# Transposes ahead of two expert stages issued in pieces over eight banks; in the state-space layers the mean products move into the recurrence and five unread products stand in their place

## Chip, core and metric

The kernel runs on one core of one Trainium2 chip. The metric is the device time of one execution in microseconds (us), from start to end; lower is better. The engines are TensorE (PE in the profile), VectorE (DVE), ScalarE (ACT), GpSimd (POOL) and SyncE (SP, which only issues DMA here).

## What is computed

A small language-model tower over 4 sequences of 1024 tokens with 64 features, all in float32: a tokenizer (convolutions and a field over positions), an attention block, an expert block with 32 experts of which each token takes one, four state-space layers, and an expert block with 8 experts of which each token takes two. The change touches the last three:

```python
h = h + _L0_ffn_ref(_layernorm(h), ...)   # logits = xf @ router_w.T; argmax; relu(x W1[e]) W2[e]
for i in range(NLAYERS):                  # _L1_attn_ref, on layernorm(h)
    z = layer_norm(h) ; y = gelu(conv(z, K_i) + D_i*z) ; z1, z2 = split(Wout_i y + bout_i)
    h = z1*sigmoid(z2) + h
h = h + _L1_ffn_ref(_layernorm(h), ...)   # gate_logits = x @ Wg; top 2 of 8; softmax; experts
```

## The kernel before

Each engine has a program written out by hand, and semaphores are all that orders them. PSUM is one tile `ps` of eight banks, `ps[:, 0]` to `ps[:, 7]`.

**Way into the first expert stage.** DVE multiplies the centred tokens by the reciprocal deviation (L1841, four instructions into `xn`, one semaphore step behind the last). PE then transposes the 32 tiles of `xn` in eight groups of four (L1117), alternately into banks 0 and 1. DVE copies the even groups to `x96` (L1846), ACT the odd ones (L773), and group k waits until group k-2 has been copied. When all eight are copied, PE makes the router logits (eight products of 64x512), which DVE and ACT copy (L1849, L775), and PE turns them back (L1130).

**State-space layers.** `step(l)` is written once for each engine and run for l = 0, in a loop for 1 and 2, and for 3. Within a layer:

- DVE scales the tokens `uu` in four feature slices (`uu_ready`, L1947 and L1948).
- PE takes each slice to the modes of 16-token chunks: `to_modes(k)`, line L906, form `big 128*32`. Its stationary operand is `uu[:, :, 4 * g + q]`, and it issues four products of 32 columns side by side. `modes_turned(k)` transposes the result (L1213). ACT (L819, L826) and DVE (L1958, L1964) copy in between.
- DVE runs the recurrence over the chunks, `for i in range(1, 7)`, L1982 to L1986, and writes the states to `sbt` (L1991 to L1997). Meanwhile PE issues the products within the chunk (L1234, 64 of them in 16 groups `g`, again with `uu[:, :, 4 * g + q]` stationary), then waits for the states and issues `from_modes` (L1242).
- Then come the gelu on ACT, transposes, the gated product `z(u)`, and `turned_back(u)` (L1282), which adds the layer's centred output to the residual held in banks 4 to 7.
- Last comes `means()`: 16 products of two columns (L906, form `cf,work 128*128 128x2`) into bank 3, which give the mean of every token of this layer's output. DVE adds them to `sums` at the beginning of the next layer (L1969). `sums` is read after the last layer only (L2036).

**Way into the second expert stage.** DVE's product into `xn1` is one instruction of 128x2048 (L2053). Then DVE makes the selector `sel` and a bias row (L2056, L2057). The transposes (L1326) alternate banks 0 and 1 as above, copies are L2060 and L866. PE then makes the gate logits (L906, 65x512), turns them (L1341) and starts on the experts' first products `hidden(n)` (128x512), which ACT passes through Relu (L875). DVE finds the two largest logits meanwhile (L2068 to L2083). Between `hidden(5)` and `hidden(6)` ACT computes the exponential for the softmax (L881, with a load of its function table ahead of it).

In the trace each float32 product counts as two MATMUL records, a transpose as one.

Of the kernel before, what the change touches and what calls it, by code (L numbers as in the profile page):

```python
# [16 lines left out]
ALU = mybir.AluOpType  # L17
ACT = mybir.ActivationFunctionType
AX = mybir.AxisListType

P = 128
B, L, D = 4, 1024, 64
# [25 lines left out]
def tower_kernel(nc, a):  # L48
    ctx = ExitStack()
    with ctx:  # L50
# [260 lines left out]
        def past(i):  # L311

            return not isinstance(i, int) or i > 0
# [258 lines left out]
        def _(act):  # L572
# [198 lines left out]
            for k in range(4):  # L771
                act.wait_ge(s["x_ps"], 2 * k + 2)
                A(x96[0:64, 8 * k + 4:8 * k + 8, :], ps[0:64, 1, :], ACT.Copy).then_inc(s["x_out"], 1)  # L773
            act.wait_ge(s["lg_ps"], 3)
# [89 lines left out]
            for k in range(4):  # L864
                act.wait_ge(s["x_ps"], 8 + 2 * k + 2)
                A(x65[0:64, 8 * k + 4:8 * k + 8, :], ps[0:64, 1, :], ACT.Copy).then_inc(s["x_out"], 1)  # L866
            act.wait_ge(s["gates_ps"], 2)
# [36 lines left out]
        def _(pe):  # L904
            def mm(out, lhsT, rhs, start=True, stop=True):
                return pe.matmul(out, lhsT, rhs, start=start, stop=stop)  # L906
# [203 lines left out]
            pe.transpose(ps[0:64, 7, 0:E0], rwr, ident[0:32, 0:32]).then_inc(s["lg_ps"], 1)  # L1110
            pe.wait_ge(s["ln_out"], 3)
            for k in range(8):

                if k >= 2:
                    pe.wait_ge(s["x_out"] if k % 2 else s["rw_out"], k // 2 if k % 2 else k // 2 + 1)
                for t in range(4):
                    ins = pe.transpose(ps[0:64, k % 2, P * t:P * t + P], xn[:, 4 * k + t], ident)  # L1117
                ins.then_inc(s["x_ps"], 1)
# [69 lines left out]

            pe.wait_ge(s["ln_out"], 4)
            mm(ps[:, 0, 0:32], turn, lnw[:, 5]).then_inc(s["turn_ps"], 1)  # L1190
# [5 lines left out]

            def step(l, last=False):

                def to_modes(k):
# [21 lines left out]
                modes_turned(1)  # L1221
                if past(l):
                    pe.wait_ge(s["mean_out"], l)
                to_modes(3)
# [5 lines left out]
                pe.wait_ge(s["t0_in"], l * 16 + 16)  # L1230
                for g in range(16):
                    for q in range(4):

                        pe.matmul(ps[32 * q:32 * q + 32, g // 4, P * (g % 4):P * (g % 4) + P], uu[:, :, 4 * g + q],  # L1234
                                  back(t0[:, 4 * g + q, :]), start=g % 4 == 0, stop=False, skip_group_check=True)
# [49 lines left out]


                def means():
                    for u in range(4):
                        for g in range(4):
                            ins = mm(ps[:, 3, 8 * u + 2 * g:8 * u + 2 * g + 2], gl[:, u, P * g:P * g + P], meaning)  # L1290
                    ins.then_inc(s["mean_ps"], 1)

                pe.wait_ge(s["yt_out_a"], l * 2 + 1)
# [14 lines left out]
                for u in range(1, 4):  # L1308
                    turned_back(u)
                means()  # L1310
            step(0)
# [7 lines left out]

            pe.wait_ge(s["ln_out"], 5)  # L1320
            pe.wait_ge(s["us_out"], 2)
            for k in range(8):
                if k >= 2:
                    pe.wait_ge(s["x_out"] if k % 2 else s["rw_out"], 12 + k // 2 if k % 2 else 5 + k // 2)
                for t in range(4):
                    ins = pe.transpose(ps[0:64, k % 2, P * t:P * t + P], xn1[:, 4 * k + t], ident)  # L1326
                ins.then_inc(s["x_ps"], 1)
            pe.wait_ge(s["rw_out"], 9)
            pe.wait_ge(s["x_out"], 16)
            pe.wait_ge(s["mask_ready"], 3)  # L1330
            pe.wait_ge(s["s_in"], S4_IN + 16 * 7)

            for c in range(8):
                ins = mm(ps[32 * (c % 4):32 * (c % 4) + 32, 3 + c // 4, :], wg32,
                         x65[0:65, 4 * c:4 * c + 4, :].rearrange("p t q -> p (t q)"))
                if c % 4 == 3:
                    ins.then_inc(s["gates_ps"], 1)
            pe.wait_ge(s["lgt_out"], 4)
            for r in range(2):
                for b in range(B):  # L1340
                    ins = pe.transpose(ps[:, 5 + r, P * b:P * b + P], lgt1[:, r, P * b:P * b + P], ident)  # L1341
            ins.then_inc(s["gates_ps"], 1)
            def hidden(n):
# [6 lines left out]

            for n in range(12):
                hidden(n)
# [59 lines left out]
        def _(v):  # L1412
# [426 lines left out]
            rstd(5)  # L1839
            for b in range(B):  # L1840
                ins = TT(xn.rearrange("p (i b) d -> p i b d", b=B)[:, :, b, :], xc[:, 8 * b:8 * b + 8],  # L1841
                         bc(lnw[:, 4, 8 * b:8 * b + 8], D), ALU.mult)
            ins.then_inc(s["ln_out"], 1)
            for k in range(4):
                v.wait_ge(s["x_ps"], 2 * k + 1)
                TC(x96[0:64, 8 * k:8 * k + 4, :].rearrange("p t q -> p (t q)"), ps[0:64, 0, :])\  # L1846
                    .then_inc(s["rw_out"], 1)
# [89 lines left out]
            def step(l, last=False):  # L1937
# [28 lines left out]

                if past(l):
                    v.wait_ge(s["mean_ps"], l)
                    TT(sums, sums, ps[:, 3, 0:32], ALU.add).then_inc(s["mean_out"], 1)  # L1969
                modes_sbuf(1)  # L1970
# [7 lines left out]

                for i in range(1, 7):
                    last_s = xa[:, :, i - 1].rearrange("p r h b -> p r (h b)")  # L1980
                    xi = xa[:, :, i].rearrange("p r h b -> p r (h b)")
                    TT(m4[:, 0:2, 0:128], last_s, bcr(lax[:, 0], 2), ALU.mult)  # L1982
                    O(TT(m4[:, 2:4, 0:128], last_s, bcr(lax[:, 1], 2), ALU.mult))  # L1983
                    O(TT(xi, xi, m4[:, 0:2, 0:128], ALU.add))  # L1984
                    TT(xi[:, 0], xi[:, 0], m4[:, 3, 0:128], ALU.subtract)
                    O(TT(xi[:, 1], xi[:, 1], m4[:, 2, 0:128], ALU.add))  # L1986
# [38 lines left out]
                if not last:  # L2025
# [4 lines left out]
                    squared(l, 3, O)  # L2030
                else:
                    v.wait_ge(s["mean_ps"], l + 1)
                    O(TT(sums, sums, ps[:, 3, 0:32], ALU.add))
# [18 lines left out]
            rstd(11)  # L2052
            TT(xn1, xc4, bc(lnw[:, 4], D), ALU.mult).then_inc(s["ln_out"], 1)  # L2053
            v.wait_ge(s["s_in"], S4_IN + 16 * 7)
            v.wait_ge(s["cleared"], 4)
            TC(sel[0:24], bc(selr, P))  # L2056
            TT(wg32[64:65, 0:E1], bgx[64:65, 0], bgx[64:65, 1], ALU.add).then_inc(s["mask_ready"], 1)  # L2057
            for k in range(4):
                v.wait_ge(s["x_ps"], 8 + 2 * k + 1)
                TC(x65[0:64, 8 * k:8 * k + 4, :].rearrange("p t q -> p (t q)"), ps[0:64, 0, :])\  # L2060
                    .then_inc(s["rw_out"], 1)
# [91 lines left out]
```

## Time and profile before

| | |
|---|---|
| median of 3 runs | 1082.28 us (1079.4 to 1085.71) |
| the profiled execution | 1083.15 us, span of its instructions 1081.0 us |
| busy share of the span | PE 66%, DVE 75%, ACT 58%, POOL 1% |
| mean granted TensorE clock | 0.814 of 2.4 GHz |
| first expert stage, way in | about 600 to 613 us of the span |
| layers 0, 1, 2, 3 | to about 755, 814, 872 and 927 us |
| second expert stage, way in to exponential | about 944 to 965 us, then dense PE work to the end |

The busy shares are averages over stages with different limits. What a change in one place is worth is read from who waits for whom in that place. Times in the rows are microseconds from the start of the span. The granted clock is a share of 2.4 GHz: 1.00 is 2.4 GHz and 0.50 is 1.2 GHz.

### The profile page before, as it was taken

The page shows a single profiled execution, that of the slowest core. Times are in us where ns is not written, and L with a number is a line of the kernel's source. Part 1 is how long each engine was busy: PE and PEld are TensorE (multiplying, and loading weights), DVE is VectorE, ACT ScalarE, POOL GpSimd, SP SyncE. Part 2 cuts the span into 40 slices and gives each one's busy share as a digit, 9 for nine tenths or more (in the row PEclk, how much of TensorE's full clock was granted, in tenths as well). Part 3 has the DMA queues.
Part 4 walks back from the last instruction along what each step waited for, and adds up shares of the span by engine and source line. Part 5 has one row for each costly group of instructions (what it writes and reads, how often), then busy time and mean ns, then how long its engine had stood idle before and what let it go on. Part 6 is the DMA issues. An engine that isn't in the chain of part 4 may idle for free. (4 is left out here: it accounts for less than half of the span.)

```text
span 1081.0 us, 11979 instructions
## 1 busy us (share of the span) xinstructions
PE 711.6 (66%) x4639; PEld 367.6 (34%) x4639; DVE 814.5 (75%) x1123; ACT 622.8 (58%) x560; POOL 8.1 (1%) x12
## 2 busy tenths in 40 slices
PE   5521226669557576557699399448485766599998
PEld 2410112233223232223433243336455464343332
DVE  6789799799889989997545644796959696654445
ACT  5759499999999999996141142124142333153441
POOL 0000000000000000000000000000000002000000
PEclk9565568679878877878799789779787887789999
DMA  8886812323142232323200300949476541000000
GB/s 282 289 327 234 294 39 78 102 95 105 62 147 86 96 109 82 118 85 115 54 1 0 156 0 1 306 161 293 175 239 228 197 115 22 0 1 1 10 10 19
DMA packets 74265, 127.95 MB, mean 118 GB/s; under 512 B 24352, under 2 KB 58912, under 8 KB 70632
## 3 DMA queue, kind: packets, MB, share of 16 engines
q1 hardware_dynamic: 74216, 127.29, 35.2%
q8 instruction: 32, 0.52, 0.2%
q14 instruction: 17, 0.14, 0.0%
HBM read 92.26 MB, written 35.01 MB: 118 GB/s over the span
## 5 line engine op out<-in xcount | busy, mean ns | idle before, releaser
L906 PE MATMUL ps<-big 128*32 128x128 f32 (+8 forms) x1192 | 251.7, 481 | 15.8 <-DVE big L1948 8.2
L1661 DVE TENSOR_TENSOR big<-big 128x4096 f32<-128x4096 f32 x32 | 140.2, 4420 | 15.9 <-ACT big L681 10.1
L906 PEld LDWEIGHTS ps<-big 128*32 128x32 f32 (+7 forms) x1192 | 102.8, 174 | 145.1 <-issue 83.1
L674 ACT ACTIVATE big<-work,lnw,prm 128x1024 f32<-128x1024 f32 x128 | 146.7, 1228 | 0.4
L906 PE MATMUL ps<-big,amp 128*64 128x512 f32 x512 | 123.5, 638 | 0.0
L681 ACT ACTIVATE big<-big,cst 128x8192 f32<-128x8192 f32 x16 | 114.0, 7127 | 2.0 <-DVE big L1651 1.9
L906 PE MATMUL ps<-pos,cf 128*32 128x128 f32 x512 | 27.2, 345 | 118.1 <-ACT pos L690 117.8
L906 PE MATMUL ps<-work 128*64 128x512 f32 (+2 forms) x192 | 69.9, 685 | 48.8 <-DVE work L1455 28.9
L1648 DVE TENSOR_SCALAR big<-work,prm 128x1024 int32<-128x1024 f32 x128 | 94.0, 808 | 0.6
L875 ACT ACTIVATE big<-ps,big 128x512 f32<-128x512 f32 x64 | 43.7, 687 | 55.9 <-PE ps L906 55.3
L2115 DVE TENSOR_TENSOR big<-big,ps 128x512 f32<-128x512 f32 x64 | 42.8, 686 | 41.3 <-PE ps L906 41.3
L1651 DVE TENSOR_SCALAR big<-big 128x8192 int32<-128x8192 int32 x16 | 70.8, 4427 | 0.6
L906 PEld LDWEIGHTS ps<-big,amp 128*64 128x64 f32 x512 | 37.5, 149 | 77.6 <-issue 77.6
L1242 PE MATMUL ps<-big,pos 128*32 128x128 f32 x512 | 25.7, 374 | 55.7 <-DVE pos L1997 55.7
L983 PE MATMUL ps<-cst,pos 128*128 128x128 f32 x256 | 47.8, 348 | 20.6 <-DMA pos<-mode_tables_t 18.1
L836 ACT ACTIVATE pos<-ps 128x512 f32<-128x512 f32 x16 | 9.6, 597 | 89.0 <-PE ps L1242 89.0
L906 PEld LDWEIGHTS ps<-pos,cf 128*32 128x32 f32 x512 | 15.3, 132 | 126.9 <-ACT pos L690 122.4
L906 PEld LDWEIGHTS ps<-work 128*64 128x64 f32 (+2 forms) x192 | 21.1, 160 | 93.6 <-issue 62.6
L983 PEld LDWEIGHTS ps<-cst,pos 128*128 128x128 f32 x256 | 38.2, 180 | 37.5 <-DMA pos<-mode_tables_t 20.7
L1242 PEld LDWEIGHTS ps<-big,pos 128*32 128x32 f32 x512 | 21.2, 152 | 59.5 <-issue 53.0
L690 ACT ACTIVATE pos<-ps 128x1024 f32<-128x1024 f32 x32 | 32.2, 1008 | 9.8 <-PE ps L906 7.0
L1473 DVE TENSOR_TENSOR big<-big 128x2048 f32<-128x2048 f32 x16 | 36.3, 2286 | 0.3 <-DVE big L1595 0.2
(343 smaller groups left out, 1058.6 us busy)
## 6 DMA issues: line engine op xcount, KB each, us to landing
mode_tables_t<-big SPq DMA_DIRECT2D x16, 1024.0 KB, 5.4
pos<-mode_tables_t SPq DMA_DIRECT2D x32, 512.0 KB, 3.5
mode_tables<-pos SPq DMA_DIRECT2D x32, 512.0 KB, 2.6
big<-mode_tables_t SPq DMA_DIRECT2D x4, 4096.0 KB, 13.4
big<-mode_tables SPq DMA_DIRECT2D x4, 4096.0 KB, 12.2
big<-taps SPq DMA_DIRECT2D x4, 4096.0 KB, 26.9
pos<-rates_and_turns SPq DMA_DIRECT2D x16, 512.0 KB, 7.6
big<-rates_and_turns SPq DMA_DIRECT2D x4, 2048.0 KB, 13.7
```

Of the source, the lines that this page charges most:

```text
L674: ins = A(eb[p][:, j, sc], xq[:, j], ACT.Exp, scale=prm[:, b, st + j, 9 + sc:10 + sc], bias=lsw[:, sc:sc + 1])
L681: A(qb[p], qb[p], ACT.Sin, scale=TWO_PI, bias=n3pi).then_inc(par["s_done"][p], 1)
L690: A(pb.rearrange("p h t -> p (h t)"), ps[:, 4:6, :].rearrange("p a b -> p (a b)"), ACT.Copy).then_inc(s["p_out"], 1)
L875: A(hid(n), ps[:, n % 3, :], ACT.Relu, bias=b1e[:, e:e + 1]).then_inc(s["hid_out"], 1)
L906: return pe.matmul(out, lhsT, rhs, start=start, stop=stop)
L983: ins = pe.transpose(ps[:, 4 + q // 4, P * (q % 4):P * (q % 4) + P], vb[:, q, :], ident)
L1242: ins = pe.matmul(ps[32 * q:32 * q + 32, k, P * (g % 4):P * (g % 4) + P], sbt[:, 4 * g + q, :], back(pt[:, 4 * g + q, :]), start=False, st ...
L1473: TT(w, w, decays.broadcast_to([P, HCH, 2, N]), ALU.mult).then_inc(s["v_ready"], 1)
L1648: ins = TS(qi[p][:, w:w + L], xd[:, j], prm[:, b, st + j, 1 + sc:2 + sc], prm[:, b, st + j, 5 + sc:6 + sc], ALU.mult, ALU.add)
L1651: TS(qi[p], qi[p], (1 << MANT) - 1, ONE_BITS, ALU.bitwise_and, ALU.bitwise_or)\
L1661: TT(w, w, q, ALU.mult).then_inc(par["mul_done"][p], 1)
L2115: TT(w, w, ps[:, 3 + n % 2, :], ALU.mult).then_inc(s["hw_out"], 1)
```

## The change

It has three parts.

1. Both ways in. DVE's product is written in four pieces of eight tiles, with a semaphore step behind each. The transposes go to banks 0 to 7, one group a bank, so group k waits for its piece only. In the second stage `sel` and the bias row are made earlier, in the last layer. `hidden(0)` is issued ahead of the gate products and `hidden(1)` behind them.
2. In layers 1 to 3 the products for the means and DVE's add of them move into the recurrence: PE issues them behind 12 of the 16 groups of L1234 and waits for DVE's add, which stands at `i == 5`, ahead of the other four groups.
3. Where the means stood between two layers, PE issues five products of 128x512 that nothing reads.

```diff
@@ PE, first way in
-            pe.wait_ge(s["ln_out"], 3)
             for k in range(8):
-                if k >= 2:
-                    pe.wait_ge(s["x_out"] if k % 2 else s["rw_out"], k // 2 if k % 2 else k // 2 + 1)
+                if k % 2 == 0:
+                    pe.wait_ge(s["ln_out"], 3 + k // 2)
+                if k == 7:
+                    pe.wait_ge(s["rw_out"], 1)
                 for t in range(4):
-                    ins = pe.transpose(ps[0:64, k % 2, P * t:P * t + P], xn[:, 4 * k + t], ident)
+                    ins = pe.transpose(ps[0:64, k, P * t:P * t + P], xn[:, 4 * k + t], ident)
@@ PE, step(l)
+                if past(l):
+                    for i in range(5):
+                        mm(ps[:, 3, :], ident, cst[:, 0:512])
...
-                if past(l):
-                    pe.wait_ge(s["mean_out"], l)
                 to_modes(3)
...
                 for g in range(16):
+                    if g == 12 and past(l):
+                        means()
+                        pe.wait_ge(s["mean_out"], l)
...
-                means()
+                if last:
+                    means()
@@ PE, second way in
+            pe.wait_ge(s["mask_ready"], 3)
+            pe.wait_ge(s["s_in"], S4_IN + 16 * 7)
+            pe.wait_ge(s["rw_out"], 6)
+            hidden(0)
             pe.wait_ge(s["rw_out"], 9)
             pe.wait_ge(s["x_out"], 16)
...
+            hidden(1)
             pe.wait_ge(s["lgt_out"], 4)
@@ DVE, step(l)
-                if past(l):
-                    v.wait_ge(s["mean_ps"], l)
-                    TT(sums, sums, ps[:, 3, 0:32], ALU.add).then_inc(s["mean_out"], 1)
                 modes_sbuf(1)
...
                 for i in range(1, 7):
+                    if i == 5 and past(l):
+                        v.wait_ge(s["mean_ps"], l)
+                        TT(sums, sums, ps[:, 3, 0:32], ALU.add).then_inc(s["mean_out"], 1)
@@ DVE, second way in
-            TT(xn1, xc4, bc(lnw[:, 4], D), ALU.mult).then_inc(s["ln_out"], 1)
+            for r in range(4):
+                c = slice(8 * r, 8 * r + 8)
+                TT(xn1[:, c], xc4[:, c], bc(lnw[:, 4, c], D), ALU.mult).then_inc(s["ln_out"], 1)
```

PE's program around layer 3, before (line numbers of the kernel before): the means close layer 2, and L1234 has its 64 products in one row.

```order
L1282 MATMUL ps<-cf,work 128x128 x12
L906 MATMUL ps<-cf,work 128x2 x16
L1312 REGISTER_ALU
L1312 COMPARE_AND_BRANCH
L906 MATMUL ps<-big 32x128 x32
L1213 MATMUL ps<-cst,big 128x128 x4
...
L906 MATMUL ps<-big 32x128 x16
L1213 MATMUL ps<-cst,big 128x128 x8
L1234 MATMUL ps<-big 32x128 x64
L1242 MATMUL ps<-big,pos 32x128 x48
```

The same place in the changed kernel (its line numbers; L1295 is `turned_back`, L1225 `modes_turned`, L1247 the products within the chunk, L1255 `from_modes`):

```order
L1295 MATMUL ps<-cf,work 128x128 x12
L1319 REGISTER_ALU
L1319 COMPARE_AND_BRANCH
L906 MATMUL ps<-cst 128x512 x5
L906 MATMUL ps<-big 32x128 x32
L1225 MATMUL ps<-cst,big 128x128 x4
...
L1225 MATMUL ps<-cst,big 128x128 x8
L1247 MATMUL ps<-big 32x128 x48
L906 MATMUL ps<-cf,work 128x2 x16
L1247 MATMUL ps<-big 32x128 x16
L1255 MATMUL ps<-big,pos 32x128 x48
```

The five unread products stand ahead of the first two `to_modes`, and the 16 products of two columns stand between the 48th and the 49th product within the chunk.

PE's program on the second way in, before: all eight gate products stand between the transposes and the first `hidden` (128x512).

```order
L1326 MATMUL ps<-cst,big 64x128 x32
L906 MATMUL ps<-big 32x512 x8
L1341 MATMUL ps<-cst,big 128x128 x8
L906 MATMUL ps<-big 128x512 x12
L1359 MATMUL ps<-cst,big 24x128 x4
```

And in the changed kernel, where L1332 are the transposes, L1358 the turn of the logits, and L1368 the turn of the weights:

```order
L1332 MATMUL ps<-cst,big 64x128 x32
L906 MATMUL ps<-big 128x512
L906 MATMUL ps<-big 32x512 x8
L906 MATMUL ps<-big 128x512
L1358 MATMUL ps<-cst,big 128x128 x8
L906 MATMUL ps<-big 128x512 x10
L1368 MATMUL ps<-cst,big 24x128 x4
```

One `hidden` now stands ahead of the gate products and one behind them; ten are left behind L1358 instead of twelve.

## Rows read from the trace of the kernel before

**Rows 1.** The chain that ended last: start us, us, what.

```profile
881.96 1.30 DVE big L1982
...
885.91 0.42 DVE big L1982
...
887.69 0.42 DVE big L1982
...
953.56 1.96 PE ps L906 x16
...
963.17 1.28 ACT L881
...
989.90 29.79 PE ps L906 x91
```

**Rows 2.** Timeline, first way in and after: start, us, engine, line, operation, [idle before].

```profile
600.26 2.50 DVE L1841 TENSOR_TENSOR big<-big,lnw 128x512 f32<-128x512 f32 x4
602.82 6.37 PE L1117 MATMUL ps<-cst,big 128*64 128x128 f32 x32 [9.53 <-DVE big L1841]
609.22 0.59 ACT L773 ACTIVATE big<-ps 64x512 f32<-64x512 f32 x1 [0.72 <-PE ps L1117]
...
623.87 1.89 PE L1138 MATMUL ps<-cst,big 128*32 128x128 f32 x8 [0.63 <-DVE big L1867]
```

**Rows 3.** Timeline, end of layer 3 to the exponential.

```profile
927.15 0.19 DVE L2033 TENSOR_TENSOR lnw<-lnw,ps 128x32 f32<-128x32 f32 x1 [4.86 <-PE ps L906]
...
943.58 2.29 DVE L2053 TENSOR_TENSOR big<-work,lnw 128x2048 f32<-128x2048 f32 x1
945.92 6.90 PE L1326 MATMUL ps<-cst,big 128*64 128x128 f32 x32 [10.69 <-DVE big L2053]
952.87 0.59 ACT L866 ACTIVATE big<-ps 64x512 f32<-64x512 f32 x1 [0.72 <-PE ps L1326]
957.12 7.89 PE L906 MATMUL ps<-big 128*128 128x512 f32 x18
963.21 0.19 DVE L2083 TENSOR_TENSOR lnw<-lnw 128x32 f32<-128x32 f32 x1
```

**Rows 4.** Short stretches: length, busy PE, PEld, DVE, ACT, POOL, granted clock, DMA.

```profile
606.00:607.00 1.00, 1.00 (x7) 0.54 (x5) 0.44 (x1) 0.39 (x1) 0.00 (x0) 0.63 0.00 0
753.00:754.00 1.00, 0.56 (x5) 0.47 (x5) 0.84 (x3) 0.00 (x0) 0.00 (x0) 0.76 1.20 298
760.00:761.00 1.00, 1.00 (x32) 1.00 (x30) 0.97 (x3) 0.50 (x1) 0.00 (x0) 0.83 0.00 0
950.80:952.00 1.20, 1.20 (x8) 0.59 (x6) 0.59 (x1) 0.45 (x1) 0.00 (x0) 0.71 0.00 0
```

**Rows 5.** Timeline of PE, end of layer 0 and layer 1.

```profile
749.93 3.63 PE L906 MATMUL ps<-cf,work 128*128 128x2 f32 x32
755.10 3.71 PE L906 MATMUL ps<-big 128*32 128x128 f32 x64 [1.54 <-DVE big L1948]
765.43 4.06 PE L1234 MATMUL ps<-big 128*32 128x128 f32 x128 [0.76 <-ACT big L826]
782.62 3.64 PE L1242 MATMUL ps<-big,pos 128*32 128x128 f32 x64 [13.13 <-DVE pos L1997]
```

**Rows 6.** Timeline of DVE, layer 1.

```profile
757.84 0.69 DVE L1947 TENSOR_TENSOR big<-big,lnw 128x512 f32<-128x512 f32 x1
...
765.37 1.55 DVE L1982 TENSOR_TENSOR big<-big 128x256 f32<-128x256 f32 x1
...
770.04 0.42 DVE L1982 TENSOR_TENSOR big<-big 128x256 f32<-128x256 f32 x1
```

**Rows 7.** DVE's copies by line, layers 1 and 3: ns min/median/max, first and last start.

```profile
L1958 DVE COPY big<-ps x2: 691/1070/1449, 876.5 to 879.9; 128x512 f32<-128x512 f32 x2
L1964 DVE COPY big<-ps x4: 592/618/1053, 761.3 to 764.7; 64x448 f32<-64x448 f32 x4
L1964 DVE COPY big<-ps x4: 597/618/1217, 877.9 to 881.3; 64x448 f32<-64x448 f32 x4
```

More of the change, by code:

```diff
@@ L772, in _ @@
                 act.wait_ge(s["x_ps"], 2 * k + 2)
-                A(x96[0:64, 8 * k + 4:8 * k + 8, :], ps[0:64, 1, :], ACT.Copy).then_inc(s["x_out"], 1)
+                A(x96[0:64, 8 * k + 4:8 * k + 8, :], ps[0:64, 2 * k + 1, :], ACT.Copy).then_inc(s["x_out"], 1)
             act.wait_ge(s["lg_ps"], 3)
@@ L865, in _ @@
                 act.wait_ge(s["x_ps"], 8 + 2 * k + 2)
-                A(x65[0:64, 8 * k + 4:8 * k + 8, :], ps[0:64, 1, :], ACT.Copy).then_inc(s["x_out"], 1)
+                A(x65[0:64, 8 * k + 4:8 * k + 8, :], ps[0:64, 2 * k + 1, :], ACT.Copy).then_inc(s["x_out"], 1)
             act.wait_ge(s["gates_ps"], 2)
@@ L1187, in _ @@
             pe.wait_ge(s["lt_out"], 1)
-            pe.wait_ge(s["ln_out"], 4)
+            pe.wait_ge(s["ln_out"], 7)
             mm(ps[:, 0, 0:32], turn, lnw[:, 5]).then_inc(s["turn_ps"], 1)
@@ L1197, in step, with means @@
             def step(l, last=False):
+                def means():
+                    for u in range(4):
+                        for g in range(4):
+                            ins = mm(ps[:, 3, 8 * u + 2 * g:8 * u + 2 * g + 2], gl[:, u, P * g:P * g + P], meaning)
+                    ins.then_inc(s["mean_ps"], 1)
+                if past(l):
+                    for i in range(5):
+                        mm(ps[:, 3, :], ident, cst[:, 0:512])
                 def to_modes(k):
@@ L1284, in turned_back @@
                     ins.then_inc(s["gt_ps"], 1)
[L1287 to L1291, printed above, removed]
                 pe.wait_ge(s["yt_out_a"], l * 2 + 1)
@@ L1318, in _ @@
                     .then_inc(s["turn_ps"], 1)
-            pe.wait_ge(s["ln_out"], 5)
             pe.wait_ge(s["us_out"], 2)
             for k in range(8):
-                if k >= 2:
-                    pe.wait_ge(s["x_out"] if k % 2 else s["rw_out"], 12 + k // 2 if k % 2 else 5 + k // 2)
+                if k % 2 == 0:
+                    pe.wait_ge(s["ln_out"], 8 + k // 2)
                 for t in range(4):
-                    ins = pe.transpose(ps[0:64, k % 2, P * t:P * t + P], xn1[:, 4 * k + t], ident)
+                    ins = pe.transpose(ps[0:64, k, P * t:P * t + P], xn1[:, 4 * k + t], ident)
                 ins.then_inc(s["x_ps"], 1)
[L1328 to L1342, printed above, removed]
             def hidden(n):
@@ L1349, in hidden @@
                     .then_inc(s["hh_ps"], 1)
-            for n in range(12):
+            pe.wait_ge(s["mask_ready"], 3)
+            pe.wait_ge(s["s_in"], S4_IN + 16 * 7)
+            pe.wait_ge(s["rw_out"], 6)
+            hidden(0)
+            pe.wait_ge(s["rw_out"], 9)
+            pe.wait_ge(s["x_out"], 16)
+            for c in range(8):
+                ins = mm(ps[32 * (c % 4):32 * (c % 4) + 32, 3 + c // 4, :], wg32,
+                         x65[0:65, 4 * c:4 * c + 4, :].rearrange("p t q -> p (t q)"))
+                if c % 4 == 3:
+                    ins.then_inc(s["gates_ps"], 1)
+            hidden(1)
+            pe.wait_ge(s["lgt_out"], 4)
+            for r in range(2):
+                for b in range(B):
+                    ins = pe.transpose(ps[:, 5 + r, P * b:P * b + P], lgt1[:, r, P * b:P * b + P], ident)
+            ins.then_inc(s["gates_ps"], 1)
+            for n in range(2, 12):
                 hidden(n)
@@ L1839, in _ @@
             rstd(5)
[L1840 to L1843, printed above, removed]
+            for r in range(4):
+                TT(xn[:, 8 * r:8 * r + 8].rearrange("p (i b) d -> p i b d", b=B),
+                   xc.rearrange("p (b i) d -> p i b d", b=B)[:, 2 * r:2 * r + 2],
+                   lnw[:, 4].rearrange("p (b i a) -> p i b a", b=B, a=1)[:, 2 * r:2 * r + 2].broadcast_to([P, 2, B, D]),
+                   ALU.mult).then_inc(s["ln_out"], 1)
             for k in range(4):
                 v.wait_ge(s["x_ps"], 2 * k + 1)
-                TC(x96[0:64, 8 * k:8 * k + 4, :].rearrange("p t q -> p (t q)"), ps[0:64, 0, :])\
+                TC(x96[0:64, 8 * k:8 * k + 4, :].rearrange("p t q -> p (t q)"), ps[0:64, 2 * k, :])\
                     .then_inc(s["rw_out"], 1)
@@ L2031, in step @@
                 else:
+                    v.wait_ge(s["s_in"], S4_IN + 16 * 7)
+                    v.wait_ge(s["cleared"], 4)
+                    TC(sel[0:24], bc(selr, P))
+                    TT(wg32[64:65, 0:E1], bgx[64:65, 0], bgx[64:65, 1], ALU.add).then_inc(s["mask_ready"], 1)
                     v.wait_ge(s["mean_ps"], l + 1)
@@ L2052, in _ @@
             rstd(11)
-            TT(xn1, xc4, bc(lnw[:, 4], D), ALU.mult).then_inc(s["ln_out"], 1)
[L2054 to L2057, printed above, removed]
+            for r in range(4):
+                c = slice(8 * r, 8 * r + 8)
+                TT(xn1[:, c], xc4[:, c], bc(lnw[:, 4, c], D), ALU.mult).then_inc(s["ln_out"], 1)
             for k in range(4):
                 v.wait_ge(s["x_ps"], 8 + 2 * k + 1)
-                TC(x65[0:64, 8 * k:8 * k + 4, :].rearrange("p t q -> p (t q)"), ps[0:64, 0, :])\
+                TC(x65[0:64, 8 * k:8 * k + 4, :].rearrange("p t q -> p (t q)"), ps[0:64, 2 * k, :])\
                     .then_inc(s["rw_out"], 1)
```

## The prediction

> **What bounds the kernel now.** I read the chain that ended last first, then the timelines of PE and DVE where it passes through the changed places, then short slices for the granted clock. Three things are to be seen.
>
> On both ways into an expert stage the chain goes from DVE's product to PE and to the copies. In the first, DVE multiplies from 600.26 to 602.76, PE starts at 602.82 after 9.53 idle, and the last copy starts at 609.22 [rows 2]. In the second, the product ends at 945.87, PE starts at 945.92, the last copy starts at 952.87 and the gate products at 953.56 [rows 1, 3]. Both are on the path, and nothing runs beside them that could hide them. Behind 989.90 the chain is PE alone, 29.8 us in one piece [rows 1], so what is gained ahead of it is kept.
>
> In the layers the chain goes through DVE. The recurrence starts at once behind the copies [rows 1, 6], and PE idles 13.13 ahead of `from_modes` [rows 5]. PE's work between the means and `from_modes` has slack, DVE's has almost none.
>
> The clock falls between layers. At 753 to 754 the granted clock is 0.76 on the way from 1.00 to 0.50, while the 32 records of the means still run (749.93 to 753.56) [rows 4, 5]: products of two columns did not hold it. It rises at 606.7, 760.3 and 951.5 by the shares in the slices [rows 4], which is 3.9, 5.2 and 5.6 behind the starts of PE's work at 602.82, 755.10 and 945.92 [rows 2, 3, 5]. Their mean is 4.9.
>
> **First way in.** Four pieces in 2.50 us [rows 2]: the first ends about 0.68 behind 600.26, and PE starts at 601.0, 1.8 earlier. A transpose costs 0.21 at 1.2 GHz (eight in 1.89 with a tail that I estimate at 0.2 [rows 2]) and half of that at 2.4. With no wait for a bank and the rise 4.9 after the start, 23 are slow and 9 fast: 5.8 us. DVE finishes its pieces by then and has one copy left. The last copy starts at 601.0 + 5.8 + 0.3 = 607.1 instead of 609.22: **-2.1** (a rise after 3.9 gives -2.6, one after 5.6 gives -1.8). Writing the product in another order costs DVE nothing that I can see: the number of elements is the same.
>
> One rule speaks against it. The Trainium skill ("TensorE: Matmul & The Clock Gate", PE-mode transpose) says that transposes do not count as activity for the clock. The trace disagrees: between 602.82 and the rise at 606.7 PE did nothing but transposes [rows 2, 4]. By the rule all 32 would be slow, and this way would gain about 1.2 and the next about 0.7.
>
> **Second way in.** PE starts at 943.58 + 0.68 + 0.06 = 944.3, and by the same sum its transposes end at 950.1. The last copy runs from 950.4 to 951.0, and `hidden(0)`, two records of 0.44 (18 in 7.89 [rows 3]), ends at 951.0 too. So it lies in the wait for the copy, and the gate products start at 951.05 instead of 953.56: **-2.5** (-3.0 to -2.2). `hidden(1)` lies in the wait for the copied logits and may cost 0.1. Without that cover each would cost 0.9.
>
> Behind this, ACT finishes `hidden(5)` at 963.16 and then loads a table until 964.45 [rows 1]. DVE had its input ready at 963.40 [rows 3]. With two `hidden` done 1.7 earlier ACT is through before DVE, and the exponential follows DVE: **-1.0**. `sel` and the bias row (0.8 us of DVE) move into 4.86 us in which DVE waits for the means of the last layer [rows 3], at no cost. The ways in give -2.1 - 2.5 - 1.0 + 0.1 = **-5.5** (-4.9 to -6.6).
>
> **The five products.** They are ten records of 0.44, 4.4 us, and start where the means did, at about 750.0. The clock is 1.00 there. They end at 754.4, ahead of 755.10, when DVE's slice lets `to_modes` begin [rows 3, 5]. They cost PE nothing and should keep the clock high for the first two `to_modes`. That shortens PE there from 3.71 to about 2.5, but PE isn't what the chain waits for.
>
> I expect it to cost DVE. When the products with `uu` stationary run at 2.4 GHz, DVE's instructions beside them are long. DVE's copy L1958 takes 1449 ns beside `to_modes(2)` and 691 otherwise; L1964 takes 1053 and 1217 ns beside `to_modes(3)` and 592 to 618 otherwise [rows 7]. That is 0.76, 0.44 and 0.60 for a block of 16 products. At 1.2 GHz DVE's product at 757.84 takes its usual 0.69 [rows 6]. The first step of the recurrence, beside L1234, takes 4.67 in layer 1 (765.37 to 770.04) and 3.95 in layer 3, where the next step takes 1.78 [rows 1, 6]. So two more blocks at the high clock cost DVE 2 x 0.6 = +1.2 in a layer. These slices are DVE's own chain, so it is paid in full. Below, the cost could be nothing; above, at the rate of L1234 (2.9 in 4.06), it is 0.9 a block.
>
> **The means.** The first 48 products of L1234 end three quarters into 4.06, at 768.5, and the means take about 3.6 more, to 772.1 or, at the low clock, 773. DVE reaches `i == 5` after the slow step and three of 1.78: 770.04 + 5.3 = 775.4 [rows 5, 6]. So DVE doesn't wait. The add (0.2) moves from one place on DVE to another; I put +0.05 for that. The last 16 products run from 775.5, some 7 us behind the 48th. The clock should have fallen by then, as it did at 753.5 beside the same means. Slow, they take 2 us to 777.6; `from_modes` starts at 782.62 [rows 5], so 5 us of slack cover it. At 1.2 GHz they leave DVE alone, which gives back a quarter of what L1234 costs it: losses of 2.9 and 2.2, mean 2.5, so -0.63. If the cover were gone, a late add would hold `from_modes` microsecond for microsecond.
>
> A layer changes by 1.2 + 0.05 - 0.63 = +0.6, three layers by **+1.9**. The sum is -5.5 + 1.9 = **-3.6**. The profiled execution took 1083.15, and I expect 1079.5 for its like. Against the median of 1082.28 this is **1078.7**.
>
> **Rivals.** *DVE isn't slowed by the earlier blocks.* Then a layer gains 0.6, and the total is -5.5 - 1.8 = -7.3: 1075.0. For it speaks that the long instructions are mostly copies out of PSUM, and that no row shows L1947 or L1948 beside a fast `to_modes`. Against it, the first step of the recurrence touches only SBUF and is hit hardest [rows 6].
>
> The Trainium skill ("SBUF — State Buffer", SBUF: two separate sides) states just this case: only the port pair shared by GpSimd and VectorE contends, and PE never makes the others wait. The rows above disagree, as GpSimd has no work there. By it the time would be this rival's.
>
> *The unread products come too slow (slower than before).* If the clock fell ahead of them, their ten records would take twice 0.44, 8.8 us, to 758.8, and hold `to_modes`, and DVE behind it, by 3.7 in each of three layers. With -0.6 for the rest this is +9.3 - 5.5 = +3.8: 1086.1. It turns to a loss from 0.75 us a record. Against it, PE works without a break ahead of them.
>
> *The ways in give half.* If the rise of the clock comes late or the exponential waits for something else, -2.8 + 1.9 = -0.9: 1081.4.
>
> **How the numbers follow.** The forecast has 0.50, the first rival 0.27, the slower one 0.08, half gains 0.15. The forecast's own range is 1076.5 to 1081 (bounds of the ways in and of the blocks). To hold 8 in 10 the range takes in the first rival and the half gains and goes a little beyond them, since the three runs shown spread by 6 us: 1073.5 to 1083.5. Half a per cent, 5.4 us, is about what a measurement tells from no change. Faster by more takes most of the first rival and a fifth of the forecast with its noise: 0.38. Slower by more takes a part of the slow rival: 0.04. The rest, 0.58, is the same.
>
> **What would show it.** The last copy of the first way in starts about 7 us behind DVE's first piece, where it was 9; the gate products start 7.5 behind DVE's product, where it was 10. The table load ends before DVE's L2083. The granted clock is 1.00 from the five products to L1234. L1947 and L1948 are longer than 0.69 in layers 1 to 3, and the first step of the recurrence shorter than before. If DVE's instructions beside the first `to_modes` stay at 0.69, I am wrong in that step, and the kernel gains more. If PE idles nowhere between the unread products and `to_modes`, the slow rival holds.

## The result, and the profile after

The changed kernel takes 1074.91 us (median of 13 runs, 1069.62 to 1078.78), the kernel before on the same chip 1083.99 (13 runs, 1077.17 to 1086.47). The ratio is 0.9926, with a 95% interval of 0.9910 to 0.9943. By the ratio that is 8.0 us less (the two medians differ by 9.1), where 3.6 less was forecast. It is near what the first rival gives (-7.3), and that rival's cause shows too: DVE's instructions beside the fast `to_modes` are not slowed. But part of the number is luck. The ways in gave 1.4 more than their sum, most of it through a gain that no case had, and how much the layers gave the runs leave open.

The profiled execution of the changed kernel took 1069.62 us, 5.3 below its own median, so it flatters the change. I read it by stretches, and for each gain I ask whether it stands in the other profiles too. The stretches run from one event on the path to the next; each number is a difference of two starts.

| stretch, us | before | after | layers only | ways only | changed again |
|---|---|---|---|---|---|
| DVE's product, first way, to router logits | 9.70 | 8.01 | 9.70 | 8.00 | 7.97 |
| router logits to the layers | 89.12 | 87.90 | 89.10 | 87.87 | 87.87 |
| layers 0 to 3 | 228.07 | 221.20 | 221.26 | 225.09 | 225.03 |
| DVE's product, second way, to exponential | 20.89 | 16.86 | 20.89 | 16.65 | 16.66 |
| exponential to DVE's last instruction | 112.85 | 112.85 | | | |

"Layers only" is `e3` below, "ways only" `e2`, "changed again" `e5`. The gains of the ways in come back in every kernel that has both as changed and stores `uu` as before: -1.7, -1.2 and -4.0 (-3.5 to -4.2), together about -7. The layers don't repeat like that: they differ by 4 us here between two executions of the same kernel.

The first way in, in the timeline (start us, us, engine, line, operation, [idle before]), answers to [rows 2]:

```profile
600.52 2.50 DVE L1851 TENSOR_TENSOR big<-big,lnw 128x512 f32<-128x512 f32 x4
...
601.26 6.50 PE L1117 MATMUL ps<-cst,big 128*64 128x128 f32 x32 [7.72 <-DVE big L1851]
...
607.80 0.59 ACT L773 ACTIVATE big<-ps 64x512 f32<-64x512 f32 x1 [0.57 <-PE ps L1117]
...
608.53 1.92 PE L906 MATMUL ps<-big 64*32 64x512 f32 x16 [0.77 <-ACT big L773]
```

The last copy starts 7.28 behind DVE's first piece, where it was 8.96. PE starts 1.8 earlier, but its transposes take 6.50, not the 5.8 forecast.

The granted clock (columns: stretch, its length, busy PE, PEld, DVE, ACT, POOL, granted clock, DMA), to be read beside [rows 4]:

```profile
607.00:608.00 1.00, 0.76 (x7) 0.46 (x4) 0.64 (x1) 0.42 (x2) 0.00 (x0) 0.97 0.00 0
624.00:625.00 1.00, 1.00 (x5) 0.52 (x4) 0.87 (x2) 0.65 (x2) 0.00 (x0) 0.94 0.00 0
752.00:753.00 1.00, 0.97 (x31) 0.97 (x32) 0.86 (x2) 0.00 (x0) 0.00 (x0) 1.00 1.18 288
767.00:768.00 1.00, 1.00 (x9) 1.00 (x8) 0.93 (x4) 0.00 (x0) 0.00 (x0) 0.74 1.21 524
781.00:782.00 1.00, 0.67 (x20) 0.40 (x12) 0.96 (x3) 0.27 (x2) 0.00 (x0) 0.93 0.00 0
```

A share of 0.97 means a rise at 607.06, which is 5.8 behind PE's start. The clock is 1.00 at 752, beside the first `to_modes`, as predicted. It falls at about 767.5, beside the means, and rises again at 781.1. (The slice of 624 to 625 is read further down.)

PE in layer 1, beside [rows 5]:

```profile
746.85 4.46 PE L906 MATMUL ps<-cst 128*128 128x512 f32 x10
752.03 2.67 PE L906 MATMUL ps<-big 128*32 128x128 f32 x64 [0.72 <-DVE big L1959]
...
761.76 3.07 PE L1247 MATMUL ps<-big 128*32 128x128 f32 x96 [0.76 <-ACT big L826]
764.75 4.52 PE L906 MATMUL ps<-cf,work 128*128 128x2 f32 x32
771.00 2.02 PE L1247 MATMUL ps<-big 128*32 128x128 f32 x32 [1.72 <-DVE lnw L1990]
778.41 3.26 PE L1255 MATMUL ps<-big,pos 128*32 128x128 f32 x64 [5.40 <-DVE pos L2008]
```

The five products end at 751.3, ahead of `to_modes`, which runs at 2.4 GHz (2.67 where it was 3.71). The means end 1.5 before DVE's add, the last 16 products (32 records) are slow (2.02) and still end 5.4 before `from_modes`. All of that is as predicted. DVE and ACT beside it, with [rows 6, 7]:

```profile
755.60 0.69 DVE L1959 TENSOR_TENSOR big<-big,work 128x512 f32<-128x512 f32 x1
...
761.69 0.95 DVE L1993 TENSOR_TENSOR big<-big 128x256 f32<-128x256 f32 x1
...
765.41 0.42 DVE L1993 TENSOR_TENSOR big<-big 128x256 f32<-128x256 f32 x1
...
770.76 0.19 DVE L1990 TENSOR_TENSOR lnw<-lnw,ps 128x32 f32<-128x32 f32 x1
```

```profile
753.41 1.31 ACT L819 ACTIVATE big<-ps 128x512 f32<-128x512 f32 x1 [3.87 <-PE ps L906]
755.46 1.26 ACT L826 ACTIVATE big<-ps 64x448 f32<-64x448 f32 x1 [0.75 <-PE ps L1225]
756.74 0.60 ACT L819 ACTIVATE big<-ps 128x512 f32<-128x512 f32 x1
```

Here the prediction's step fails. Beside the fast `to_modes` ACT's copies do double (1.31 and 1.26 instead of 0.60), but DVE's product at 755.60 takes its usual 0.69, beside PE's third `to_modes` at 2.4 GHz. All 24 such instructions of layers 1 to 3 do. The first step of the recurrence takes 3.72 (761.69 to 765.41) where it took 4.67.

The second way in, beside [rows 3]:

```profile
934.06 2.50 DVE L2070 TENSOR_TENSOR big<-work,lnw 128x512 f32<-128x512 f32 x4
...
934.90 5.24 PE L1332 MATMUL ps<-cst,big 128*64 128x128 f32 x32 [9.38 <-DVE big L2070]
...
939.97 3.93 PE L906 MATMUL ps<-big 128*128 128x512 f32 x20
...
940.17 0.59 ACT L866 ACTIVATE big<-ps 64x512 f32<-64x512 f32 x1 [0.28 <-PE ps L1332]
...
940.92 0.16 PEld L906 LDWEIGHTS ps<-big 65*32 65x32 f32 x8 [0.76 <-DVE big L2073]
...
948.96 1.28 ACT L881 ACT_TABLE_LOAD   x1
...
950.70 0.19 DVE L2096 TENSOR_TENSOR lnw<-lnw 128x32 f32<-128x32 f32 x1
950.92 0.23 ACT L881 ACTIVATE lnw<-lnw 128x32 f32<-128x32 f32 x1 [0.68 <-DVE lnw L2096]
```

The row of 20 at 939.97 holds `hidden(0)` (two records), the gate products (16) and `hidden(1)`. Since it is one row, I take the load of the gate products' weights as their start: 940.92, and in the kernel before

```profile
953.52 0.19 PEld L906 LDWEIGHTS ps<-big 65*32 65x32 f32 x8 [0.96 <-DVE big L2060]
```

It stands 6.86 behind DVE's product, where it was 9.94, and the exponential 10.00 behind it, where it was 10.95. The table load ends at 950.24, ahead of DVE's L2096, and the exponential follows DVE.

### The profile page after: what moved, and what is told of

The parts are those of the page before. It is cut to its first block and busy times, and to the rows that moved or that the text cites. A ratio compares the mean times of both kernels' runs of the same rounds, so it can differ in the third digit from the quotient of the medians.

```text
span 1067.5 us, 12044 instructions
## 1 busy us (share of the span) xinstructions
PE 717.3 (67%) x4669; PEld 368.4 (35%) x4669; DVE 810.8 (76%) x1126; ACT 625.0 (59%) x560; POOL 8.1 (1%) x12
## 5 line engine op out<-in xcount | busy, mean ns | idle before, releaser
L906 PE MATMUL ps<-big 128*32 128x128 f32 (+8 forms) x1192 | 247.1, 458 | 15.3 <-DVE big L1959 7.6
L906 PEld LDWEIGHTS ps<-big 128*32 128x32 f32 (+7 forms) x1192 | 98.4, 177 | 147.2 <-issue 83.2
L1255 PE MATMUL ps<-big,pos 128*32 128x128 f32 x512 | 22.6, 342 | 32.7 <-DVE pos L2008 32.7
L658 ACT ACTIVATE work<-work 128x2048 f32<-128x2048 f32 x16 | 30.4, 1901 | 7.9 <-DVE work L1651 7.9
```

The costliest lines, as they stand in the source:

```text
L658: A(xq, xd, ACT.Square).then_inc(s["xq_ready"], 1)
```

## Experiments

Three sets of four kernels ran on three chips; kernels of one set share the runs of the kernel before (medians 1083.68, 1082.42 and 1083.78).

**First set: the parts apart.** `e1` takes the five products out:

```diff
-                if past(l):
-                    for i in range(5):
-                        mm(ps[:, 3, :], ident, cst[:, 0:512])
```

> The changed kernel without the five unread products. Reading A (the forecast's: the high clock in the first two to_modes costs DVE 0.6 a block): without them the clock falls ahead of to_modes as before, DVE is spared 1.2 a layer, and this kernel is 3 to 4 us faster than the changed one, some 11 to 12 us below before. Reading B (the profile of the changed kernel: DVE's products into uu stay at 0.69 beside fast to_modes): the products cost nothing and give PE a lead, so without them the kernel is 1 to 3 us slower than the changed one, 5 to 7 us below before. Reading C: the products do nothing that reaches the end; within 0.5 us of the changed kernel.

Measured: 1077.48, ratio 0.9925 (0.9908 to 0.9943). The clock falls ahead of `to_modes`, which takes 3.72 again. The layers take 227.9 in its profile against 221.2. That pair of profiles doesn't price the products, though: in the profile of `e12` (below), whose layers are those of the changed kernel, they take 227.7. The total is that of the changed kernel (0.9926), so the first forecast's reading, by which this kernel would be 3 to 4 us faster, is out.

`e2` has the ways in only (means and add where they were, no unread products), `e3` the layers only (ways in as before):

> Both ways in as changed, the layers as before (means between the layers, no unread products). The forecast has -5.5 us for this part (bounds -4.9 to -6.6), the profiles of before and after show -1.7 and -4.0. If the ways carry the whole change of 8 us instead, this is 8 us below before and the layers gave nothing.

> The layers as changed (means in the recurrence, five unread products), both ways in as before. Reading A (forecast): 1.9 us slower than before. Reading B: 1.8 to 3 us faster than before. The two parts should add up to the whole, 8 us.

Measured: ways only 1076.5, ratio 0.9921 (0.9901 to 0.9941); layers only 1080.76, ratio 0.9979 (0.9961 to 0.9996). The forecast had the layers at +1.9, and the interval of the second lies wholly below 1. The ways in alone are as good as the whole change. By their ratios the two parts add up to 10.8 us where the whole gives 8.0; the intervals are about 2 us to either side, so that is no contradiction, and no measure of the layers either.

`e4` moves the means ahead of all 16 groups, and the add to `i == 3`:

```diff
-                    if g == 12 and past(l):
+                    if g == 0 and past(l):
...
-                    if i == 5 and past(l):
+                    if i == 3 and past(l):
```

> The changed kernel with the means ahead of all 64 products within the chunk and DVE's add at i == 3 in place of 5, so that all 64 wait until two steps of the recurrence are over and start at a clock that has fallen. If the products at the high clock are what makes the first step 3.7 to 4 us, that step is 1.8 in layers 1 to 3 and the kernel is 3 to 6 us faster than the changed one; steps beside the late products stay at 1.8 as long as the clock is 0.50. If the first step is long for another reason, it stays at 3.7 and the kernel is not faster. If the late products (8 us at 1.2 GHz) hold from_modes, PE's idle time ahead of from_modes is gone and the kernel is slower.

Measured: 1077.01, ratio 0.9943 (0.9923 to 0.9962). Layer 1:

```profile
764.39 0.42 DVE L1993 TENSOR_TENSOR big<-big 128x256 f32<-128x256 f32 x1
764.46 5.44 PE L906 MATMUL ps<-cf,work 128*128 128x2 f32 x32 [0.76 <-ACT big L826]
...
766.18 0.42 DVE L1993 TENSOR_TENSOR big<-big 128x256 f32<-128x256 f32 x1
...
770.01 0.19 DVE L1990 TENSOR_TENSOR lnw<-lnw,ps 128x32 f32<-128x32 f32 x1 [2.09 <-PE ps L906]
...
770.25 5.14 PE L1247 MATMUL ps<-big 128*32 128x128 f32 x128 [0.35 <-DVE lnw L1990]
...
772.93 1.55 DVE L1995 TENSOR_TENSOR big<-big 128x256 f32<-128x256 f32 x1
```

The first step takes 1.79 when the means, not the products with `uu`, run beside it. The means, most of them at the low clock, take 5.44, and DVE waits 2.09 for them. And the loss comes back: while the products within the chunk run slow, DVE's instructions of this form take 0.42 to 0.44 (the first one beside them 0.61); as the clock rises again at about 772.9, the instruction then running takes 1.55. The cost goes with these products at 2.4 GHz, wherever they stand. So the gain of 3 to 6 us over the changed kernel that the expectation named did not come.

**Second set: again, a later add, one way, and the operand's layout.** `e5` is the changed kernel once more. `e6` has the means at `g == 0` as in `e4`, and the add at `i == 4`. `e7` is the kernel before with the first way in alone.

> The changed kernel once more, for a second profile and a ratio on the same chip as the three below. Its profiled execution (1069.62 us) lay 5.3 below the median of its 13 runs. If the clock's rises fall at the same places of the program again, the layers' stretches (56.6, 56.4 and 52.6 us) come again to 0.2 us; if they shift, a layer is 1 to 2.6 us longer wherever the clock rises only behind the first half of from_modes.

> As the kernel with all 64 products behind the means, but DVE's add at i == 4. In that run DVE waited 2.09 us at i == 3 for means that took 5.4 us at the low clock. A step later (1.78) the wait is 0.3 at most, so a layer is 1.8 us shorter than there, three layers 5 us: some 1072 us, 11 below before and 2 to 3 below the changed kernel. Rival: the 64 products then end too late at the low clock, or the clock rises under them and DVE pays the 2 us at step 4 in place of step 1; then it is level with the changed kernel.

> The kernel before with the first way in alone changed. The forecast's sum gives -2.1 us. The profiles show -1.70 up to the router logits and another -1.2 between the logits and the layers, in every kernel that has this part. If that second gain comes from this part (the program stands 1.7 earlier to a clock whose rise did not move with it), it is here too, -2.9 in all; if it comes from elsewhere, it is missing and the stretch from the logits to the first to_modes is 89.1 us, not 87.9.

Measured: `e5` 1075.86, ratio 0.9941 (0.9917 to 0.9964); `e6` 1074.28, ratio 0.9924 (0.9899 to 0.9949); `e7` 1080.52, ratio 0.9981 (0.9961 to 1.0001). In `e6` DVE waits for nothing (steps 1.78, 1.78, 1.89, 1.97, 1.84), but one later instruction takes 1.90 when the clock rises. The two intervals overlap, so it is no better version that I could show. In `e7` the first way takes 8.04 and the stretch from the logits to the layers 87.92: the 1.2 that no case of mine had belongs to the first way in. The stretches show it; the total alone can't be told from no change. Its second way in is the old one and takes 21.8, where the kernel before and `e3` take 20.9: the clock rises earlier in it and falls once more (0.50 from 950.8 to 954.2). So the old way in varies with the clock as well, and -4.0 is a gain against its shorter form.

`e8` gives the products within the chunk 32 neighbouring elements of `uu` as their stationary operand. The sizes and counts are the same, the values are not: it takes other elements, so its states and output are others.

```diff
-   ..., uu[:, :, 4 * g + q],
+   ..., uu[:, :, :].rearrange("p t d -> p (t d)")[:, 32 * (4 * g + q):32 * (4 * g + q) + 32],
```

> The changed kernel with 32 neighbouring elements of uu as the stationary operand of the products within the chunk, in place of every 64th element; it computes other values there. If the strided load is what makes DVE's first step long (3.7 us in layers 1 to 3, 3.9 in layer 0), that step falls to about 1.8. If it is the moving operand or something else that these products share with fast to_modes, the step stays at 3.7.

Measured: one run, 1068.69, and in its profile the layers take 217.5. DVE's first step (its lines are one higher there) with a copy ahead of it, then PE beside it:

```profile
759.27 1.22 DVE L1976 COPY big<-ps 64x448 f32<-64x448 f32 x1 [0.23 <-PE ps L1225]
...
762.56 0.43 DVE L1994 TENSOR_TENSOR big<-big 128x256 f32<-128x256 f32 x1
...
764.34 0.42 DVE L1994 TENSOR_TENSOR big<-big 128x256 f32<-128x256 f32 x1
```

```profile
762.63 2.83 PE L1247 MATMUL ps<-big 128*32 128x128 f32 x96 [0.76 <-ACT big L826]
```

PE is at 2.4 GHz (96 records in 2.83), and the first step takes 1.78, in all four layers; the changed kernel has 2.90, 3.72, 4.02 and 3.63. So neither PE's clock nor its products as such hold DVE up, but the load of a stationary operand whose elements lie 256 bytes apart, at the high clock above all. The copy at 759.27 stands beside `to_modes`, whose operand was left as it was, and still takes 1.22.

**Third set: can the layout be had, and two checks.** `e9` stores `uu` feature by feature, so that the kernel's own values lie side by side for PE:

```diff
-        uu = cut(w4, 32, D)
+        uu = cut(w4, D, 32).rearrange("p d t -> p t d")
```

> The changed kernel with uu laid out by feature, so that the 32 token tiles of one feature are neighbours and every stationary operand of to_modes and of the products within the chunk is contiguous; all values are the reference's. The run with neighbouring elements had a first step of 1.78 us in all four layers where the changed kernel has 2.9 to 4.5. If the strided load was the cause, the first step is 1.78, the copies beside fast to_modes fall from 1.1 to 1.3 us to 0.6 to 0.7, and the kernel is 7 to 9 us faster than the changed one, some 15 below before. Rival: DVE now writes uu with a stride of 32 elements; if that costs it, L1958 and L1959 rise above 0.69 and take the gain back, or PE's moving reads of uu at the layers' entry grow.

Measured: 1084.95, ratio 1.0016 (1.0001 to 1.0032), 12 us above the changed kernel on the same chip (`e11`, below). Layer 0:

```profile
700.75 1.03 DVE L1958 TENSOR_TENSOR big<-big,lnw 128x512 f32<-128x512 f32 x1
...
715.55 0.42 DVE L1993 TENSOR_TENSOR big<-big 128x256 f32<-128x256 f32 x1
...
717.34 0.42 DVE L1993 TENSOR_TENSOR big<-big 128x256 f32<-128x256 f32 x1
```

The first step is 1.79, as the theory wants, here with the kernel's own values. So are the copies: in `e8` the one beside `to_modes` took 1.22, and here, where that operand lies side by side too, it takes 0.62 beside PE at 2.4 GHz:

```profile
771.77 0.62 DVE L1975 COPY big<-ps 64x448 f32<-64x448 f32 x1 [0.23 <-PE ps L1225]
```

```profile
771.67 1.08 PE L906 MATMUL ps<-big 128*32 128x128 f32 x32
```

All 16 copies of this line in the four layers take 0.61 or 0.62. But DVE now works with a stride of 128 bytes. Its products on `uu`, which read and write it, take 1.03 to 1.10 instead of 0.69; L1933, which only writes it, takes 1.02 instead of 0.69. And the loss is not DVE's alone. Of the 12 us, 5.4 lie between the router logits and the layers (93.3 against 87.9): DVE's product over all of `uu` takes 3.59 there instead of 2.29, and the records of L1193, in which `uu` is PE's moving operand, take

```profile
688.74 7.37 PE L1193 MATMUL ps<-big 128*128 128x128 f32 x32
```

where the changed kernel has 5.11. At a granted clock of 1.00 they follow each other by 0.22, there by 0.11. The price moved from PE's stationary reader to DVE and to PE's moving reader, and they have more work on `uu` than the recurrence has slow steps. Both rivals of the expectation hold.

`e10` is `e1` again, `e11` the changed kernel a third time, and `e12` issues both early `hidden` behind the gate products, in the loop where they were:

> The changed kernel without the five unread products, again, on one chip with the changed kernel itself. Its ratio before was 0.9925 and that of the changed kernel 0.9926 and 0.9941, while the profiles put the four layers at 227.9 us without the products and 221.2 and 225.0 with them. If the products are worth the 3 to 6 us of the profiles, this run is as much slower than the changed one; if the profiles caught lucky executions, the two are within 1.5 us.

> The changed kernel for the comparison with the run without products on the same chip: ratio 0.992 to 0.995 to before, and the stretches outside the layers to 0.1 us as in its two profiles (8.0, 87.9, 16.7 to 16.9 us).

> The changed kernel with hidden(0) and hidden(1) behind the logits as before. The forecast gave 1.0 us to them, because ACT's table load then ends before DVE's part: without them the stretch from DVE's product to the exponential is 17.6 to 18 us in place of 16.7 to 16.9. Rival: ACT waits for DVE either way and the stretch stays at 16.8.

Measured: `e10` 1076.82, ratio 0.9935 (0.9917 to 0.9953); `e11` 1073.0, ratio 0.9910 (0.9888 to 0.9932); `e12` 1076.08, ratio 0.9927 (0.9909 to 0.9945). On this chip the five products are worth 3.8 by the medians, but the intervals overlap; the changed kernel and `e1` have the same ratio. The three ratios with the products average 0.9926, the two without 0.9930, which is half a microsecond. So it is not shown that they are worth anything in the total, and not excluded that they are worth 2 or 3. For `e12` the second way tells more than the total:

```profile
947.03 0.19 PEld L906 LDWEIGHTS ps<-big 65*32 65x32 f32 x8 [1.01 <-issue]
...
956.68 1.28 ACT L881 ACT_TABLE_LOAD   x1
957.98 0.23 ACT L881 ACTIVATE lnw<-lnw 128x32 f32<-128x32 f32 x1
```

DVE's product started at 940.08, so the gate products' load follows at 6.95, within what it is with `hidden(0)` ahead of it (6.64 to 7.39 in the profiles of `e2`, `e5`, `e11` and the changed kernel). `hidden(0)` costs the gate products nothing. The exponential stands 10.95 behind that load, as in the kernel before, and directly behind the table load; it is 10.00 or 10.01 in those four. So the order of `hidden` is worth 0.95. The pieces, the banks and the earlier selector, which no run takes apart, give the rest.

## Why the prediction was off, step by step

**First way in: right, a little small.** Forecast -2.1 (-1.8 to -2.6), measured -1.7. PE's early start came as worked out (0.74 behind DVE's). What was off in the term is the rise of the clock: I put it 4.9 behind PE's start, and it came 5.8 behind. In all profiles it comes 6.45 to 6.6 behind the start of DVE's product, whether PE begins 0.74 or 2.56 behind that. Starting PE earlier did not bring the rise forward.

**A gain that I had not seen: -1.2 behind the first way.** Unlike the first rise, the later ones did move, and by more than the work. Counted from the start of DVE's product, the router logits come 1.7 earlier, and the next rise 3.4 earlier (23.6 instead of 27.0). So it comes 15.6 behind the start of the logits (at 624.1), where it was 17.3 (627.2), and the first expert products meet it. The kernel before, its timeline and its slice:

```profile
625.55 3.57 PE L906 MATMUL ps<-big 96*128 96x512 f32 x6
```

```profile
627.00:628.00 1.00, 1.00 (x3) 0.38 (x2) 0.00 (x0) 0.64 (x2) 0.00 (x0) 0.89 0.00 0
```

And the kernel after, whose slice of 624 to 625 stands above:

```profile
624.12 2.75 PE L906 MATMUL ps<-big 96*128 96x512 f32 x6
```

That is 0.8 of the 1.2. The other 0.4 is the same thing at the next rise, which the records of L1193 ahead of the layers meet: it stood 91.8 behind DVE's product and now stands 88.5 behind it, and the 32 records take 5.11 instead of 5.51. Why the later rises moved by 3.4 is open.

**Second way in: right.** Up to the gate products I had -2.5, and they measure -3.1 (9.94 to 6.86, just outside my -2.2 to -3.0; the other profiles lie between -2.5 and -3.3, by where the clock rises). The exponential and `hidden(1)` had -1.0 and +0.1, and measure -0.95. The ways in as I had summed them make -5.7 where I had -5.5. With the gain behind the first way they make -7, beyond my range for them by 0.3.

**DVE slowed by two more fast `to_modes`: this step failed.** It had +1.2 a layer, +3.6 in all. The `uu` products took 0.68 to 0.70 in every kernel but `e9`, and `e3` puts the layers below the time before. The layers are worth between nothing (the whole change against `e2`) and -2.3 (`e3` alone), where I had +1.9. I had priced a new neighbour by rows of copies and of the recurrence. The doubt was named ("no row shows L1947 or L1948 beside a fast `to_modes`"), but weighed too lightly.

The mechanism behind those rows is real: `e4`, `e8` and `e9` show that the loads of the strided operand at 2.4 GHz make the first step long. Why the `uu` products are spared is open. ACT's copies double at the very moment when DVE's product beside them does not. What spares it was not tried.

This bears on a rule of the Trainium skill ("SBUF — State Buffer", SBUF: two separate sides), by which only GpSimd and VectorE hold each other up. The total that it led to is near what came, partly by luck, as said above. Its reason is not what the runs show: the copy of 1.31 and the first step of 3.72 stood beside PE, and with another operand the step took 1.78. The other rule of the Trainium skill that I weighed ("TensorE: Matmul & The Clock Gate", PE-mode transpose) is that transposes don't count as activity for the clock; it would have left all 32 slow. The trace disagrees again: PE did nothing but transposes from 601.26 to the rise at 607.06.

**The means, the add and the slack: right but for one term.** The first step is shorter by 0.95, 0.70 and 0.32 in the three layers, mean 0.66, where I had 0.63. One pair of profiles is weak evidence, as layer 0, which the edit leaves alone, differs by 0.98 in it (3.88 and 2.90). Over all profiles the first step of layers 1 to 3 averages 4.18 with the layers as before (three profiles) and 3.60 as changed (`e3`, `e12` and three of the changed kernel), which is 0.58. `from_modes` waits for DVE and not for PE. DVE doesn't wait for the means either, but for layer 1 of `e11` and `e8`, where PE paused within them and DVE waited 0.58 and about 1.5. `e4` shows the case that I had excluded by arithmetic: with the add two steps earlier DVE does wait, 2.09.

The term that was off is the late quarter. I had it cost DVE nothing at 1.2 GHz. The add costs 0.11 (the step ahead of it takes 1.89), where I had 0.05. But the step at `i == 5` takes 1.96 to 2.41 beside those 16 products in every kernel that has them there with the strided operand, and 1.77 or 1.78 with neighbouring elements (`e8`, `e9`). In layer 3 of `e12`:

```profile
887.86 0.61 DVE L1991 TENSOR_TENSOR big<-big 128x256 f32<-128x256 f32 x1
```

```profile
887.39 2.01 PE L1247 MATMUL ps<-big 128*32 128x128 f32 x32 [1.50 <-DVE lnw L1987]
```

```profile
888.00:889.00 1.00, 1.00 (x28) 0.94 (x20) 0.96 (x2) 0.00 (x0) 0.00 (x0) 0.50 0.00 0
```

The granted clock is 0.50, and DVE's instruction takes 0.61 where it takes 0.42 alone. So 0.2 to 0.6 of the 0.63 is lost again.

**The five products: right.** They come in time and hold the clock, and PE idles 0.72 between them and `to_modes`, so the slow rival is out. What holding the clock is worth stays open, as said at `e10`.

**Spread.** The layers take 221.2, 225.0 and 220.1 in three profiles of the changed kernel, 221.3 and 227.7 in two more with the same layers (`e3`, `e12`), and 228.1, 225.1 and 223.2 in three with the layers as before. Most of it is where the clock rises in `from_modes`. When it rises 2.6 to 4.4 behind their start, the stretch from the first to the last of them takes 7.4; when it rises 7.9 to 9.1 behind, 8.8 to 9.4. The short profile of the changed kernel has the rise at about 781 (slice above); `e10`, whose layers take 227.6, at about 790:

```profile
789.00:790.00 1.00, 1.00 (x28) 0.91 (x20) 0.73 (x1) 0.00 (x0) 0.00 (x0) 0.54 0.00 0
```

In layers 1 to 3 the late rise comes 5 times in 15 with the changed layers, 3 times in 9 with those of before, and 6 times in 6 without the five products (`e1`, `e10`). The changed layers show both, as often as before, so I don't count that difference for the edit, though it is much of what the profiled pair shows in the layers (-6.9). Whether the products make the early rise likelier is not shown by two profiles without them.

## What to carry to other kernels

When work is pulled forward in a program whose clock rises and falls, look at the next stages too: 1.7 us won in one place brought another 1.2 behind it, because the rises behind it moved by 3.4, more than the work did. One profile of each kernel does not price a change where the clock's rises wander: layers with the same program took 220.1 to 227.7. A price for contention holds for the instruction it was measured on; where no row shows the pair that the change creates, the honest forecast keeps "no cost" as its equal. If a stationary operand is strided, compare a contiguous one before counting on a reordering, and cost the stride of all who write and read the tile in the same sum.

## What the runs showed of the hardware

- A stationary operand with its elements 256 bytes apart, loaded at 2.4 GHz, stretches DVE's and ACT's SBUF work beside it: the first step of the recurrence takes 2.9 to 4.7 instead of 1.78, copies 1.1 to 1.45 instead of 0.6 to 0.7. At 1.2 GHz it is less: the step beside the last quarter of such loads takes 1.96 to 2.41, and single instructions up to 0.69 instead of 0.42. With neighbouring elements nothing is left of it, neither in the step (`e8`, `e9`) nor in the copies (`e9`). One kind of instruction, DVE's products into `uu`, showed nothing of it at either clock.
- DVE writing 512 float32 elements with a stride of 128 bytes takes 1.02 instead of 0.69, reading and writing them so 1.03 to 1.10. PE's products of 128 columns whose moving operand is strided so follow each other by 0.22 instead of 0.11 at 2.4 GHz (`e9`).
- The first rise of the clock in the first way in kept its distance from DVE's product (6.45 to 6.6) in all profiles, though PE started 1.8 earlier in some. The next one came 3.4 earlier in those (23.6 instead of 27.0), and so did the one after it (88.4 instead of 91.8) in all of them but `e9`.
- Products of two columns did not hold the clock: it fell during the means in the kernel before (753.5, as the last of them ended) and in the changed kernel (767.5, 2.7 behind their start), and 32 records of them took 4.5 to 5.4 where they took 3.6.
